# A fused adaptive-layernorm layer: the instruction order of four engines is made anew

## The edit

The same instructions stand in another order on TensorE, VectorE, ScalarE and GpSimd, in the steps and in the lists of the end. On ScalarE six more relus of a batch (4 to 9) stand at the end of the step before, ahead of the projection's copy, and the others are spread between the exponentials. On TensorE the first value projection stands ahead of the scores, and both transposes of the second layernorm behind the first attention product. On VectorE the FFN set-up goes from the start of the third step (i = 2) into the second, and the set-up of the shift from the end into the third step; the statistics and the accumulations are interleaved anew. On GpSimd the gating of Wout and the residual adds move by up to a step. The waits move with their instructions.

```diff
             def step(i, live):
-                if live(i - 2):
-                    add_attention(i - 2, 1)
-                if live(i - 3) and halved(i - 3):
+                if live(i - 3):
                     add_bias(i - 3, 1)
                 if live(i - 2):
                     rsqrt(1, i - 2)
                     normalise(1, i - 2)
-                if live(i - 3):
-                    gate_wout(i - 3)
                 if live(i):
                     low_h(i, 0)
                     low_h(i, 1)
-                if live(i - 2) and halved(i - 2):
+                if live(i - 2):
                     add_bias(i - 2, 0)
+                if live(i - 1):
+                    add_attention(i - 1, 0)
                 if 3 <= i < 7:
                     set_up_diag(2 * i - 6)
                     set_up_diag(2 * i - 5)
                 if i == 0:
                     low_wv()
-                if live(i - 1):
-                    add_attention(i - 1, 0)
                 if live(i + 1):
                     rsqrt(0, i + 1)
+                if live(i - 1) and i < B - 2:
+                    gate_wout(i - 1)
+                if live(i + 1):
+                    normalise(0, i + 1)
+                if live(i - 1) and i < B - 1:
+                    add_attention(i - 1, 1)
                 if live(i - 3):
                     add_projection(i - 3)
-                if live(i + 1):
-                    normalise(0, i + 1)
+            gate_wout(B - 3)
             add_attention(B - 2, 1)
-            add_bias(B - 3, 1)
             rsqrt(1, B - 2)
             normalise(1, B - 2)
-            gate_wout(B - 3)
             add_attention(B - 1, 0)
             end_rstd(0)
             end_normalise(0)
             end_normalise(1)
+            add_bias(B - 3, 1)
...
 
             def step(i, live):
                 if live(i - 3):
-                    relus(i - 3, 4, 5, 6, 7, 8, 9, 10, 11, 12, 13)
+                    relus(i - 3, 10)
                 if live(i - 1):
                     round_v(i - 1, 0)
+                if live(i - 3):
+                    relus(i - 3, 11)
+                if live(i - 1):
                     exps(i - 1, 0)
+                if live(i - 3):
+                    relus(i - 3, 12)
+                if live(i - 1):
                     exps(i - 1, 1)
+                if live(i - 3):
+                    relus(i - 3, 13, 14, 15)
+                if live(i - 1):
                     round_v(i - 1, 1)
-                if live(i - 3):
-                    relus(i - 3, 14, 15)
-                if live(i - 1):
+                    round_pt(i - 1, 0)
                     exps(i - 1, 2)
-                if live(i) and i > 0:
+                if live(i):
                     modulate(0, i, 0)
-                if live(i - 1):
-                    round_pt(i - 1, 0)
-                if live(i) and i > 0:
                     round_h(i, 0)
-                if live(i) and i > 0:
+                if live(i - 1):
+                    round_pt(i - 1, 1)
+                if live(i):
                     modulate(0, i, 1)
                 if live(i - 1):
-                    round_pt(i - 1, 1)
                     exps(i - 1, 3)
-                if live(i) and i > 0:
+                if live(i):
                     round_h(i, 1)
                 if i == 0:
-                    modulate(0, i, 0)
-                    round_h(i, 0)
-                    modulate(0, i, 1)
-                    round_h(i, 1)
                     round_wv()
+                if live(i - 2):
+                    modulate(1, i - 2, 0)
                 if live(i - 1):
                     round_pt(i - 1, 2)
                 if live(i - 2):
-                    modulate(1, i - 2, 0)
                     modulate(1, i - 2, 1)
                 if live(i):
                     round_t(i, 0)
                 if live(i - 2):
-                    relus(i - 2, 0, 1)
+                    relus(i - 2, 0, 1, 2)
                 if live(i):
                     round_t(i, 1)
                 if live(i - 2):
-                    relus(i - 2, 2, 3)
+                    relus(i - 2, 3)
+                if live(i - 2) and i < B - 1:
+                    relus(i - 2, 4, 5, 6, 7, 8, 9)
                 if live(i - 3):
...
-            relus(B - 3, 14, 15)
+            relus(B - 3, 15)
             modulate(1, B - 2, 0)
             modulate(1, B - 2, 1)
-            for j in range(0, 4):
-                relus(B - 2, j)
+            relus(B - 2, 0)
             end_modulate(0)
-            for j in range(4, 7):
-                relus(B - 2, j)
+            relus(B - 2, 1, 2, 3, 4)
             end_modulate(1)
+            relus(B - 2, 5, 6)
+            end_relus(1, 0)
+            end_relus(1, 1)
             relus(B - 2, 7)
-            for j in range(0, 5):
-                end_relus(1, j)
+            end_relus(1, 2)
+            end_relus(1, 3)
+            end_relus(1, 4)
             end_copy_sum(0)
-            for j in range(5, 7):
-                end_relus(1, j)
+            end_relus(1, 5)
             end_copy_sum(1)
+            end_relus(1, 6)
             end_relus(1, 7)
             end_store(1)
...
 
             def step(i, live):
                 if live(i - 1):
+                    project_v(i - 1, 0)
                     scores(i - 1, 0)
                     scores(i - 1, 1)
-                if live(i - 1) and i > 1:
-                    project_v(i - 1, 0)
-                if live(i - 1):
                     project_v(i - 1, 1)
-                if live(i - 1):
                     scores(i - 1, 2)
                     transpose_p(i - 1, 0)
                 if live(i) and i > 0:
                     transpose_x(0, i, 0)
                 if live(i - 1):
                     scores(i - 1, 3)
+                    transpose_p(i - 1, 1)
                 if live(i) and i > 0:
                     transpose_x(0, i, 1)
-                if live(i - 1):
-                    transpose_p(i - 1, 1)
                 if i == 1:
                     modulation(2, (SB, CB))
+                if live(i - 1):
+                    attend(i - 1, 0)
                 if live(i - 2):
                     transpose_x(1, i - 2, 0)
-                if live(i - 1):
-                    attend(i - 1, 0)
+                    transpose_x(1, i - 2, 1)
+                if live(i - 1):
                     transpose_p(i - 1, 2)
-                if live(i - 2):
-                    transpose_x(1, i - 2, 1)
                 if live(i):
                     project_t(i, 0)
                 if live(i - 2):
...
-            scores(B - 1, 3)
             project_v(B - 1, 0)
             transpose_p(B - 1, 0)
+            scores(B - 1, 3)
+            transpose_p(B - 1, 1)
             project_v(B - 1, 1)
-            transpose_p(B - 1, 1)
             transpose_p(B - 1, 2)
...
             hidden(B - 2)
+            end_transpose_x(0)
             output_halves(B - 3)
-            end_transpose_x(0)
             end_hidden(0)
             end_transpose_x(1)
-            end_sum(0, 0)
-            end_sum(0, 1)
...
-            end_output(0)
+            end_output_tile(0)
             output(B - 2, 0)
+            end_output_tile(1)
             output(B - 2, 1)
-            end_output(1)
+            end_output_tile(2)
+            end_output_tile(3)
...
 
                 if live(i - 2):
                     weigh(i - 2, 1)
+                late(5)
                 if live(i - 1):
                     row_max(i - 1, 0)
-                if i == 1:
-                    low_v(0, 0)
                 late(6)
                 if live(i - 1):
                     row_max(i - 1, 1)
-                late(7)
+                    low_v(i - 1, 0)
                 if live(i - 2):
                     token_stats(1, i - 2, 1)
                     aggregate(1, i - 2)
-                if live(i - 1) and i > 1:
-                    low_v(i - 1, 0)
+                late(7)
                 if live(i - 1):
                     row_max(i - 1, 2)
                 late(8)
                 if live(i - 1):
+                    low_pt(i - 1, 0)
+                late(9)
+                if live(i - 1):
                     low_v(i - 1, 1)
-                late(9, 10)
+                late(10)
                 if live(i - 1):
                     row_max(i - 1, 3)
-                    low_pt(i - 1, 0)
                 late(11)
                 if live(i - 1):
                     low_pt(i - 1, 1)
                 if i == 1:
                     mod_columns(2, 1)
                 late(12)
-                if live(i + 1) and i > 0:
-                    token_stats(0, i + 1, 0)
+                if live(i - 1):
+                    recip(i - 1)
                 late(13)
-                if live(i - 1):
-                    recip(i - 1)
-                late(14)
                 if i == 0:
                     set_up_gates()
-                    statistics(0, 1)
-                if live(i + 1) and i > 0:
```

(199 more changed lines are left out.)

## The program it belongs to

```python
mod = (silu(c) @ wmod).reshape(8, 6, 1, 256)         # sa, ca, ga, sb, cb, gb
ga, gb = (sign(g) * maximum(abs(g), 0.25) for g in (ga, gb))
h = layernorm(x) * (1 + ca) + sa
q, k, v = h @ WQ, h @ WK, h @ WV
x = x + ga * (softmax(causal(q @ k.T / 16)) @ v)
h = layernorm(x) * (1 + cb) + sb
s = h @ Win + bin_                                   # 64 columns m
g = (relu(s[..., None] * W1 + b1) * W2).sum(-1) + b2 # 16 inner units for each m
x = x + gb * (g @ Wout + bout)
```

## Where the time went without the edit

| | before |
|---|---|
| median time | 189.76 us |
| profiled execution: its time, its span | 190.61 us, 188.8 us |
| TensorE matmul busy | 178.2 us (94%) |
| VectorE busy | 159.2 us (84%) |
| ScalarE busy | 140.3 us (74%) |
| GpSimd busy | 126.0 us (67%) |
| chain that ended last | TensorE 55%, VectorE 18%, issue 11%, ScalarE 8% |

### One profiled run, no edit

One profiled execution on the slowest core, in us unless ns is written; L12 is line 12 of the kernel. 1 busy time (PEld: TensorE's weight loads), 2 busy tenths in 40 slices (PEclk: granted clock), 3 DMA queues, 4 the chain that ended last, 5 costly groups with the idle time before them and its releaser, 6 DMA issues.

```text
span 188.8 us, 4032 instructions
## 1 busy us (share of the span) xinstructions
PE 178.2 (94%) x1244; PEld 150.2 (80%) x1244; DVE 159.2 (84%) x452; ACT 140.3 (74%) x310; POOL 126.0 (67%) x159
## 2 busy tenths in 40 slices
PE   7899999989999999999999999999999999877992
PEld 7898888978698859986898689768977789736781
DVE  1548557986789999999999999999998799997983
ACT  2083484149799979998899889988998897568640
POOL 4535524847868897989799879987997364655000
PEclk9999999999999999999999999999999999996999
DMA  5980159155440001500020003000300030003015
GB/s 190 317 256 13 21 141 355 64 166 161 158 139 0 5 0 57 165 3 2 33 84 0 0 1 113 2 0 2 115 0 0 0 116 0 2 0 111 3 34 190
DMA packets 13161, 14.25 MB, mean 75 GB/s; under 512 B 2594, under 2 KB 12234, under 8 KB 13012
## 3 DMA queue, kind: packets, MB, share of 16 engines
q1 hardware_dynamic: 11876, 12.68, 21.1%
q10 hardware_dynamic: 1264, 1.32, 2.1%
HBM read 9.76 MB, written 4.24 MB: 74 GB/s over the span
## 4 chain that ended last, share of the span: by engine, by line
PE 55%; DVE 18%; issue 11%; ACT 8%; DMA 3%; POOL 2%; ACTq 1%; DVEq 0%; POOLq 0%
PE A L676 7%; PE A L677 5%; PE A L678 5%; PE C L676 5%; ACT relu L550 4%; DVE D L1078 4%; PE D L823 3%; PE C L678 3%; PE C L677 3%; DMA wmod_sb<-L_wmod 3%; PE D L721 3%; PE B L676 3%; PE B L678 2%; PE B L839 2%; PE B L677 2%
## 5 line engine op out<-in xcount | busy, mean ns | idle before, releaser
L550 ACT ACTIVATE relu<-D,relu_bias_h,w1h 128x256 f32<-128x256 f32 x96 | 46.9, 602 | 1.8 <-PE D L823 1.8
L1078 DVE SCALAR_TENSOR_TENSOR D<-relu,w2h,D 128x256 f32<-128x256 f32 x84 | 40.4, 481 | 2.4
L355 POOL TENSOR_SCALAR xn<-xs,negmean,rstd 128x256 f32<-128x256 f32 x58 | 32.0, 566 | 1.9 <-issue 1.5
L384 POOL TENSOR_TENSOR h_lo<-h_full,h_hi 128x512 fp32r<-128x512 f32 x16 | 20.5, 1282 | 13.6 <-ACT h_hi L500 13.5
L394 POOL TENSOR_TENSOR xs<-xs,y 128x512 f32<-128x512 f32 x15 | 19.3, 1289 | 9.4 <-DVE y L1063 9.1
L1000 DVE BATCH_NORM_STATS2 stat<-xs 128x6 f32<-128x256 f32 x60 | 22.2, 414 | 3.9 <-DMA xs<-L_attn_x 2.6
L676 PE MATMUL C<-v_hi,pt_lo 128*128 128x256 f32 x80 | 23.8, 298 | 1.4 <-DVE pt_lo L1043 1.3
L347 POOL TENSOR_TENSOR rstd<-veps,minus_half 128x4 f32<-128x4 f32 x15 | 15.3, 1023 | 11.6 <-DVE veps L1012 10.5
L678 PE MATMUL C<-v_hi,pt_hi 128*128 128x256 f32 x80 | 22.4, 280 | 0.0
L677 PE MATMUL C<-v_lo,pt_hi 128*128 128x256 f32 x80 | 22.4, 280 | 0.0
L507 ACT ACTIVATE probs<-B,negmax 128x128 f32<-128x128 f32 (+3 forms) x31 | 16.5, 546 | 6.4 <-DVE negmax L1037 6.3
(11 more groups left out here) (177 smaller groups left out, 511.6 us busy)
## 6 DMA issues: line engine op xcount, KB each, us to landing
xs<-L_attn_x SPq DMA_DIRECT2D x7, 512.0 KB, 4.0
out<-xs SPq DMA_DIRECT2D x14, 256.0 KB, 2.4
gates<-gate_scratch SPq DMA_DIRECT2D x1, 1792.0 KB, 10.4
bias_all<-bout_scratch SPq DMA_DIRECT2D x1, 768.0 KB, 4.6
wmod_sb<-L_wmod SPq DMA_DIRECT2D x2, 256.0 KB, 3.8
wmod_sb<-L_wmod ACTq DMA_DIRECT2D x2, 256.0 KB, 4.6
wmod_sb<-L_wmod SPq DMA_DIRECT2D x1, 512.0 KB, 8.2
xs<-L_attn_x SPq DMA_DIRECT2D x1, 256.0 KB, 2.7
```

Of the source, the lines that this page charges most:

```text
L355: pool.tensor_scalar(xn[n][:, i, :], xs[:, b, i, :], negmean[n][:, i:i + 1], rstd[n][:, i:i + 1], ALU.add, ALU.mult).then_inc(xn_p[n], 1)
L384: pool.tensor_tensor(h_lo[:, k, :], h_full[0][:, k, :], f(h_hi[:, k, :]), ALU.subtract).then_inc(h_lo_made, 1)
L550: act.activation(half_unit(u), expand_bank(b, 0)[:, 0:HS], ACT.Relu, bias=relu_bias_h[:, u:u + 1], scale=w1h[:, u:u + 1]).then_inc(relu_a, 1)
L1078: dve.scalar_tensor_tensor(acc[b % 2][:, 0:HS] if u == INNER - 1 else running, half_unit(u), w2h[:, u:u + 1], running, ALU.mult, ALU.add). ...
```

## Timing with the edit

Run time went down by 0.74%.

The changed kernel takes 188.59 us (median of 20 runs, 187.80 to 190.93) beside 190.20 us for the kernel before (20 runs; the forecast started from 189.76, the median of the first three): the ratio is 0.9926 with a 95% interval of 0.9907 to 0.9945 (the two medians alone give 0.9915). On a second chip it took 188.51 us beside 190.49. The forecast was 187.0 us: the time lies inside the range, but the gain, 1.6 us, is little more than half of the 2.8 us that was forecast, and the case given 0.60, faster by over 1%, did not come.

The account below looks back on a forecast made before the run. The prediction took TensorE and VectorE as full in the middle steps, so only idle gaps could be won, the larger ones at both ends. 189.76 - 1.0 (middle) - 0.9 (start) - 0.9 (end) = 187.0 us, range 184.8 to 189.7.

Parts of the forecast that it names:

- the middle: Five full middle steps: a new order wins back only idle gaps, 0.2 us a step, 1.0 us in all.
- The start: Between 30 and 48 us: moving the FFN set-up a step earlier on VectorE removes most of TensorE's idle time, 0.9 us.
- The end: Last 25.8 us: the new order fills half of VectorE's 1.7 us of idle time, a gain of 0.9 us.
- the three causes that the forecast named: At the end: earlier last-batch statistics, shift set-up moved out, transposes ahead of the outputs; together 0.9 us.
- The way to the other side: Steps: relus delay the projection's copy and next second score block, 0.7 us a step, about 191.5 us; slower by over 1%: 0.11.

## Review

### Why the prediction came out half right

**What made the outcome.** The gain of 1.6 us comes in about equal parts from the start and the end of the run, and the steps between give a little back. With the new steps and the old end the kernel took 189.74 us, with the old steps and the new end 189.73, the unchanged kernel 190.49 and the whole change 188.51 on the same chip. The middle steps take 19.41 us each, against 19.32 before.

**The step that failed: the middle.** The forecast read TensorE's idle time of 0.24 us a step and VectorE's 0.6 as what a new order could win, and counted 0.2 for each of five steps, 1.0 in all. Measured: 0.09 more in each step, 0.35 over four, so this term was wrong in sign and 1.35 us off, more than the whole miss of 1.2 us in the gain (2.8 forecast, 1.6 measured). Idle time at an engine was not what set the step. What set it is a loop over several engines: when the last score block has been read, the buffer of h is free, ScalarE does five tasks in a row, GpSimd makes the low part of h, and the projection on TensorE waits for that. From the mask of that block (the matmul that closes it) to the second half of the projection this takes 4.70 us in the changed kernel and 4.55 before; the rest of the step takes 14.7 to 14.8 us in either. The new VectorE order made the second low part of v behind two other operations; TensorE's transposes, for which ScalarE's third task in the row waits, came 0.19 us later by it. With that one operation put back ahead, and all else new, the way takes 4.55 us again, a step 19.27 us and the kernel 187.90 beside 190.21: the waiting low part of v is the cause of the longer step.

TensorE's busy time hid this. It is 19.06 us of 19.30 before, 19.16 of 19.40 in the changed kernel and 18.98 of 19.27 with the one operation put back, so it rose and fell with the length of the step, at the same work. On the matmul row the wait of 0.19 us between two groups shows only as the difference of their starts; the weight loads show it as 0.22 us of idle time, which is gone with the one operation put back. The Trainium skill's page "Trainium Kernel Development and Optimization", section "Performance Expectations", calls matmul busy time "a bad metric for how close a kernel is to roofline", since matmuls are pipelined, and points to the weight loads' busy share; the traces agree, as the weight loads are busy 15.82 of 19.30 us before and 15.74 of 19.40 after, 82% and 81%, while the matmuls are busy 99% in both.

**The start.** Forecast 0.9 us from the FFN set-up taken out of VectorE's third step. Up to the hidden layer of batch 1 two traces give 0.9 and 1.35 us behind the first score block: the size came out, but largely by luck, as the reason holds for the smaller part. Put back alone, the set-up costs 0.6 us in the third step, but where it now stands TensorE waits up to 0.5 us for the low part of t made behind it; with it put back 0.74 us of the gain remain, so 0.1 to 0.6 hang on its place. Of the 0.74, 0.40 us fell in the fourth step, whichever place the set-up had (18.33 us with it put back, 18.32 without, 18.72 before). Which of the other moves made them stays open.

**The end.** Forecast 0.9 us, half of VectorE's idle time. The first half of the last batch's hidden layer now starts 3.75 us behind that of the batch before, in place of 5.76; it follows the earlier weighting and statistics on VectorE, for with VectorE's old end list alone put back it is 5.71 again, and the first half starts 5.5 us behind the first statistics in both. Of the 2.0 us some 0.8 are given back behind it: with the old end lists and a granted clock of 0.997 over the run the rest took 17.16 us, in the changed kernel 17.92; why is not shown. Less the 0.2 us that the step ahead of it got longer, 1.0 us remains. Of the three causes that the forecast named, the earlier statistics are the one that the runs show; that half of the idle time came so near the balance of a gain and two losses is luck.

**The way to the other side** was the copy of the projection, which now stands behind seven relus. It ended 1.0 us before the score block that needs it, and TensorE nowhere waited for it.

**The sum.** 1.0 (end) and 0.9 to 1.35 (start), less 0.35 (middle), make 1.5 to 2.0 us; measured were 1.6 on one chip and 2.0 on the other. The two traces differ by 2.8 because the one before holds a stretch at a lower clock in its end, where the first half of that hidden layer took 1.79 us in place of 1.10, and the one after started quickly.

### What to carry to other kernels

Where two engines are 97 to 99% busy in a step, look for the loop that closes over the step before counting idle time as gain: follow one buffer from its last reader over every engine to its next reader, and see what stands on that path in each list. A reordering can be judged by distances between landmarks on one engine, which told 0.1 us a step here when the times of single executions spread over 3 us. End lists made together belong together: one engine's old list among three new ones cost 2.0 us against the kernel before.

### What was not expected of the hardware

TensorE's granted clock fell in one execution at the very start, to 0.50, the lower level of 1.2 GHz, between 12 and 14 us, after a wait of 0.66 us for weights that another execution of the same kernel did not show; eight matmuls took 3.06 us in place of 1.99, and 2.15 us were lost by the first score block. Of these 2.15 us, 0.75 lie ahead of the product of the modulation, which started at 7.71 us in place of 6.96, and 1.40 behind its start. Together they are more than the whole change brings on either chip, in a stretch of set-up matmuls that are the same in both kernels. In the kernel before, TensorE waited 0.50 us for the same weights and its granted clock stayed at 1.00.
